# Attention sweep of a post-norm block: SP's order with the shift stored first, score products over 64 rows, values padded to 32 columns

**Trace summary.** The page is one execution under the profiler, slowest core; times in us unless marked ns, Lnnn a source line. Parts: engine busy times, 40 slices in busy tenths (PEclk is TensorE's granted clock), DMA queues, the critical chain, the costliest instruction groups (busy, mean ns, idle before and its releaser), DMA issues. The chain is left out here.

```text
span 5259.4 us, 84908 instructions
## 1 busy us (share of the span) xinstructions
PE 4551.8 (87%) x33339; PEld 2318.1 (44%) x33340; DVE 2952.6 (56%) x4409; ACT 2863.8 (54%) x5420; POOL 800.3 (15%) x693
## 2 busy tenths in 40 slices
PE   7517989999999999999999999999999999955484
PEld 4304444444444444444444444444444444444363
DVE  3215665656655666446546666666465655446544
ACT  4312665657665666446646666666476656710153
POOL 0000110111111111111101111111111111122375
PEclk8856786779876877557758788877587757976697
DMA  6665454445444444424434445444344444163255
GB/s 202 206 174 128 114 138 100 108 102 122 113 105 104 113 117 98 105 75 110 102 91 111 105 114 121 116 105 112 85 109 104 106 104 98 32 211 125 63 132 128
DMA packets 427067, 605.86 MB, mean 115 GB/s; under 512 B 33120, under 2 KB 373696, under 8 KB 406208
## 3 DMA queue, kind: packets, MB, share of 16 engines
q1 hardware_dynamic: 392352, 559.76, 42.4%
q0 software_dynamic: 13312, 20.98, 2.2%
q10 hardware_dynamic: 21024, 19.93, 1.2%
HBM read 358.49 MB, written 245.21 MB: 115 GB/s over the span
## 5 line engine op out<-in xcount | busy, mean ns | idle before, releaser
L258 ACT ACTIVATE a_probs<-a_ps_ring 128x512 f32<-128x512 f32 x4096 | 2295.1, 596 | 1541.2 <-PE a_ps_ring L384 1392.0
L322 DVE CUSTOM_DVE_ANT_1 a_s_win<-a_ps_b,a_bias_win 128x1024 f32<-128x1024 f32 x960 | 1175.9, 1225 | 939.8 <-PE a_ps_b L354 939.2
L316 DVE TENSOR_REDUCE a_maxima<-a_ps_a 128x1 f32<-128x1024 f32 x1024 | 1252.9, 1224 | 705.8 <-PE a_ps_a L354 630.1
L436 PE MATMUL a_ps_acc<-a_probs,a_v_head 128*17 128x256 f32 x16384 | 1615.6, 474 | 0.4 <-ACT a_probs L258 0.4
L384 PE MATMUL a_ps_ring<-a_q_st,a_ka 50*128 50x512 f32 (+3 forms) x2304 | 1058.9, 517 | 198.8 <-DMA a_q_st<-a_shift_lo 192.3
L234 POOL TENSOR_TENSOR a_s_win<-a_s_win,a_neg_max 128x1024 f32<-128x1024 f32 (+2 forms) x320 | 488.0, 1547 | 3625.4 <-DVE a_neg_max L331 3625.4
L384 PE MATMUL a_ps_ring<-a_q_st,a_kb 50*128 50x512 f32 (+3 forms) x2048 | 839.0, 465 | 0.0
L384 PEld LDWEIGHTS a_ps_ring<-a_q_st,a_ka 50*128 50x128 f32 x2304 | 486.0, 240 | 791.9 <-ACT a_probs L258 440.0
L354 PE MATMUL a_ps_a<-a_ka,a_q_st 48*128 48x512 f32 (+3 forms) x1664 | 752.7, 526 | 25.5 <-DVE a_maxima L316 25.4
L354 PE MATMUL a_ps_b<-a_kb,a_q_st 48*128 48x256 f32 (+3 forms) x1664 | 709.4, 436 | 0.8 <-DVE a_maxima L322 0.5
L384 PEld LDWEIGHTS a_ps_ring<-a_q_st,a_kb 50*128 50x128 f32 x2048 | 411.8, 223 | 481.2 <-ACT a_probs L258 293.8
(11 more groups left out here) (204 smaller groups left out, 2951.0 us busy)
## 6 DMA issues: line engine op xcount, KB each, us to landing
between_skew<-a_bias_rows SPq DMA_DIRECT2D x256, 512.0 KB, 6.5
a_bias_win<-between_skew SPq DMA_DIRECT2D x128, 512.0 KB, 4.1
a_bias_win<-between_skew SPq DMA_DIRECT2D x128, 384.0 KB, 3.7
a_ka<-between_ka_parts SPq DMA_DIRECT2D x128, 272.0 KB
a_q_st<-between_q_parts SPq DMA_DIRECT2D x128, 256.0 KB
a_kb<-between_kb_parts SPq DMA_DIRECT2D x128, 256.0 KB
a_ka<-between_ka_parts SPq DMA_DIRECT2D x128, 136.0 KB
between_q_parts<-p_parts SPq DMA_DIRECT2D x32, 512.0 KB
```

What stands on the lines that cost most here:

```text
L258: act.activation(probs[:, 4 * (n % 2) + c, :], ps_ring[unit % 3][:, :], ACT.Exp).then_inc(ring_used, 1)
L316: dve.tensor_reduce(maxima[buf][:, t, 0:1], ps_a[:, :], AX.X, ALU.max).then_inc(max_a, 1)
L322: dve.tensor_tensor_reduce(out=kept, in0=ps_b[:, :].rearrange("p (a w) -> p a w", a=2), in1=bias_win[:, 0:t + 2:t + 1, :], scale=1.0, scal ...
L436: last = pe.matmul(ps_acc[32 * c:32 * c + VW, cols], v_head[r % SLOTS][:, n, :], probs[:, 4 * (n % 2) + c, cols], start=n == 0 and half == ...
```

**Starting point.**

| | before |
|---|---|
| three runs | 5193.75, 5295.96, 5263.26 us; median 5263.26 us |
| profiled execution | 5261.15 us, span of the core 5259.4 us |
| mean granted TensorE clock | 0.741 |
| busy share of the span | PE 87%, PEld 44%, DVE 56%, ACT 54%, POOL 15% |
| 0 to 411 us (projections) | PE busy 193.00 us |
| 411 to 4604 us (attention) | PE busy 3983.12 us, 29616 matmuls, granted clock 0.74 |
| 4604 to 5259 us (merge, routing, experts) | PE busy 375.70 us |
| PE waiting for the store of shift_lo, in attention | 192.3 us in 29 waits, longest 10.9 us |
| PE's other waits in attention | 25.4 us for ps_a, 6.6 us issue, 1.6 us for ps_b |
| SP waiting for a write of the skew image | 2456.9 us in 252 waits, longest 25.3 us |

**Computes.**

```python
# layer 0: attention with a learned relative bias, then residual and layer norm
B, L, E, H, K = 4, 2048, 256, 16, 64        # D = E // H = 16
qh, kh, vh = split(q @ in_proj_weight.T + in_proj_bias)     # 64 (batch, head) pairs of 2048 x 16
scores = einsum('bhid,bhjd->bhij', qh / sqrt(D), kh)
bias_r = einsum('bhid,rd->bhir', qh / sqrt(D), rel_pe)
bias   = take_along_axis(bias_r, clip(j - i, -K, K) + K)    # one of 129 biases per (i, j)
attn   = softmax(scores + bias)
x = layernorm(x + (attn @ vh) @ out_w.T + out_b)
# layer 1: 8 experts, each takes its top 256 tokens of a batch, rotary attention among them,
# output scaled by the gate and scatter-added; then residual and layer norm
x = layernorm(x + experts(x))
```

**Patch.** There are three parts. First, SP's program order inside a step: the shift of the pair is stored before the last chunk of the bias image is waited for and read back; the first chunk is written between the loads for pass 1 and those for pass 2 and read behind them; the reading of the last chunk is left to the next step. Second, the products of both passes take all 64 rows of their half of the partitions, where they took 48 and 50; the added rows of the queries and keys are set to zero (or multiply a zero row) by memsets at the start, for which the first loads and the first products now wait. Third, the values are held 32 columns wide with zeros from column 17 on, and the product with the probabilities loads all 32.

```diff
--- before.py
+++ after.py
@@ -71,7 +71,7 @@
         ka = [sb(f"ka{j}", [P, LA], F32R) for j in range(SLOTS)]
         kb = [sb(f"kb{j}", [P, L], F32R) for j in range(SLOTS)]
         pe_st = sb("pe_st", [P, RB], F32R)
-        v_head = [sb(f"v_head{j}", [P, NT, VW], F32) for j in range(SLOTS)]
+        v_head = [sb(f"v_head{j}", [P, NT, 32], F32) for j in range(SLOTS)]
         bias_rows = sb("bias_rows", [P, NT, RB], F32)
         bias_win = sb("bias_win", [P, 1 + NT, CH], F32)
         s_win = sb("s_win", [P, 3 + 2 * NT, RB], F32)
@@ -91,6 +91,7 @@
 
         const_done = sem("const_done")
         zero_done = sem("zero_done")
+        values_zero = sem("values_zero")
         pe_loaded = sem("pe_loaded")
         loaded1 = [sem(f"loaded1_{j}") for j in range(SLOTS)]
         loaded2 = [sem(f"loaded2_{j}") for j in range(SLOTS)]
@@ -116,8 +117,8 @@
 
         block = ctx.enter_context(nc.Block())
 
-        rows1 = slice(0, KROWS)
-        rows2 = slice(64, 64 + KROWS + 2)
+        rows1 = slice(0, 64)
+        rows2 = slice(64, 128)
 
         @block.sync
         def _(sp):
@@ -137,13 +138,15 @@
                                      parts[bass.ds(s, 1), 0:n, :, :].rearrange("s a d l -> (s a d) l")).then_inc(loaded[j], 16)
 
             def load_pass1(s):
-                if s >= SLOTS:
+                if s < SLOTS:
+                    sp.wait_ge(ones_done, 6 * s + 6)
+                else:
                     sp.wait_ge(max_b, NT * (s - SLOTS + 1))
                 load_pair(s, 0, loaded1)
 
             def load_pass2(s):
                 if s < SLOTS:
-                    sp.wait_ge(ones_done, 2 * s + 2)
+                    sp.wait_ge(ones_done, 6 * s + 6)
                 else:
                     sp.wait_ge(ring_ready, RING[("exp", s - SLOTS + 2, LAG - 1, 3)] + 1)
                 load_pair(s, 64, loaded2)
@@ -151,7 +154,9 @@
             def load_values(s):
                 if s >= SLOTS:
                     sp.wait_ge(av_done, NT * (s - SLOTS + 1))
-                sp.dma_start(v_head[s % SLOTS][:, :, :], values[bass.ds(s, 1), :, :].rearrange(
+                if s < SLOTS:
+                    sp.wait_ge(values_zero, s + 1)
+                sp.dma_start(v_head[s % SLOTS][:, :, 0:VW], values[bass.ds(s, 1), :, :].rearrange(
                     "s p (n w) -> (s p) n w", w=VW)).then_inc(v_loaded[s % SLOTS], 16)
 
             def store_acc(s):
@@ -189,19 +194,24 @@
             def step(s):
                 if has_pair(s - 1):
                     store_shift(s - 1)
+                if has_pair(s) and s > 0:
+                    read_skew(s, NC - 1)
                 if has_pair(s + 2):
                     load_pass1(s + 2)
                 if has_pair(s + 1):
+                    write_skew(s + 1, 0)
                     load_pass2(s + 1)
-                for c in range(NC):
-                    if has_pair(s + 1):
+                    read_skew(s + 1, 0)
+                if has_pair(s - 2):
+                    store_acc(s - 2)
+                if has_pair(s + 1):
+                    load_values(s + 1)
+                    for c in range(1, NC):
                         write_skew(s + 1, c)
-                        read_skew(s + 1, c)
-                    if c == 0:
-                        if has_pair(s - 2):
-                            store_acc(s - 2)
-                        if has_pair(s + 1):
-                            load_values(s + 1)
+                        if c < NC - 1:
+                            read_skew(s + 1, c)
+                if 2 <= s < 2 + B:
+                    sp.dma_start(x_rows[s - 2, :, E:XR], turns).then_inc(turned, 16)
 
             load_pass1(0)
             load_pass1(1)
@@ -213,8 +223,6 @@
                 read_skew(0, c, first=True)
             for s in range(NH + 2):
                 step(s)
-                if 2 <= s < 2 + B:
-                    sp.dma_start(x_rows[s - 2, :, E:XR], turns).then_inc(turned, 16)
             sp.wait_ge(acc_stored, 16 * NC * NH)
             sp.wait_ge(turned, 16 * B)
 
@@ -222,6 +230,8 @@
         def _(pool):
             pool.memset(s_win[:, 2:2 + NT, :], 0.0).then_inc(const_done, 1)
             pool.memset(ident[:, :], 0.0).then_inc(const_done, 1)
+            for j in range(SLOTS):
+                pool.memset(v_head[j][:, :, :], 0.0).then_inc(values_zero, 1)
             pool.memset(bias_win[:, 1:1 + NT, RB:CH], 0.0).then_inc(const_done, 1)
             pool.wait_ge(const_done, 3)
             pool.affine_select(out=ident[:, :], in_=ident[:, :], compare_op=ALU.not_equal, fill=1.0, base=0,
@@ -302,7 +312,10 @@
         def _(dve):
             for j in range(SLOTS):
                 for keys in (ka[j], kb[j]):
+                    dve.memset(keys[32:64, :].bitcast(F32), 0.0).then_inc(ones_done, 1)
                     dve.memset(keys[96:128, :].bitcast(F32), 1.0).then_inc(ones_done, 1)
+                for row in (32, 96):
+                    dve.memset(q_st[j][row:row + 32, :].bitcast(F32), 0.0).then_inc(ones_done, 1)
             dve.memset(bias_win[:, 0, :], 0.0)
             dve.memset(bias_win[:, 1, 0:P // 2], 0.0)
             dve.memset(bias_win[:, NT, RB - P // 2:RB], 0.0)
@@ -342,6 +355,8 @@
             def pass1_bank(s, t, part):
                 j = s % SLOTS
                 out = ps_a if part < 2 else ps_b
+                if NT * s + t == 0 and part == 0:
+                    pe.wait_ge(ones_done, 6 * SLOTS)
                 if part % 2 == 0 and NT * s + t > 0:
                     pe.wait_ge(max_a if part < 2 else max_b, NT * s + t)
                 lhs = q_st[j][rows1, t * P:(t + 1) * P]
@@ -404,7 +419,7 @@
                 free_ring(unit)
                 out = ps_ring[unit % 3]
                 for h in range(2):
-                    last = pe.matmul(out[:, h * RB:(h + 1) * RB], q_st[j][rows1, (t + h) * P:(t + h + 1) * P], pe_st[rows1, :],
+                    last = pe.matmul(out[:, h * RB:(h + 1) * RB], q_st[j][0:KROWS, (t + h) * P:(t + h + 1) * P], pe_st[0:KROWS, :],
                                      start=True, stop=True)
                 last.then_inc(ring_ready, 1)
 
@@ -429,11 +444,12 @@
                 if half == 0:
                     pe.wait_ge(ring_used, RING[("exp", s1, t1, 3)] + 1)
                 if half == 0 and n == 0:
+                    pe.wait_ge(values_zero, SLOTS)
                     pe.wait_ge(v_loaded[r % SLOTS], 16 * (r // SLOTS + 1))
                     if r > 0:
                         pe.wait_ge(acc_kept, r)
                 for c in range(NC):
-                    last = pe.matmul(ps_acc[32 * c:32 * c + VW, cols], v_head[r % SLOTS][:, n, :], probs[:, 4 * (n % 2) + c, cols],
+                    last = pe.matmul(ps_acc[32 * c:32 * c + 32, cols], v_head[r % SLOTS][:, n, :], probs[:, 4 * (n % 2) + c, cols],
                                      start=n == 0 and half == 0, stop=n == NT - 1 and half == 1)
                 if half == 1:
                     last.then_inc(av_done, 1)
```

**Forecast.** The prediction took PE, paced by its granted clock, to bound attention; 5263 us less 790 for 22 gaps gone, plus 40 for memsets and wider values, gave about 4510, lowered to 4460 us, 8 times in 10 within 4250 to 4900.

**After the run.** New time over old: 0.872, so faster.

| | before | changed |
|---|---|---|
| runs | 5193.75, 5295.96, 5263.26 us | 4550.17, 4553.02, 4575.94 us |
| median | 5263.26 us | 4553.02 us |
| profiled execution, span | 5261.15 us, 5259.4 us | 4550.17 us, 4548.4 us |
| granted clock, whole span | 0.741 | 0.890 |
| attention | 4193 us, clock 0.74 | 3492 us, clock 0.93 |

The ratio is 0.872 (95% interval 0.857 to 0.887). It leaves out runs more than 1.5% above the fastest of their kernel, which count as slow (here 5295.96 us); the medians are over all runs, and where a kernel's runs lie wide apart the fastest is given too. The stretches are counted from the clock's record in the trace, here and in the experiments, without any that begins before 490 us.

The account below looks back on a forecast made before the run.

Parts of the forecast that it names:

- The forecast's own sum: Whole kernel: 5263 - 790 + 40, about 4510 us, before the last adjustment to 4460 us.
- the further 50 us taken off it: Whole kernel: from about 4510 to 4460 us, because the spread was said to lean to fewer gaps.
- the clock is what attention hangs on: Attention: PE busy 3983 of 4193 us, its pace set by the clock; about 1040 us hang on 29 gaps.
- a gap cost some 36 us in all: PE's waits for the shift in attention: 7 us idle each, the rest the slow stretch behind it.
- the 247 in 25 us: PE in attention: matmuls at clock 1.00, putting all 29,616 at 2998 us; 140 at 0.50.
- the 150 us that it allowed on top: Attention at full clock: 3150 us taken instead of 2998, for a cold first pair and short waits.
- 22 of 29 gaps gone: PE's waits for shift_lo: issuing the shift about 5 us earlier removes 22, at 36 us each 790 us less.
- The added rows change neither the columns streamed nor the count of instructions: Products of both passes in attention: the added rows got no term of their own in the sum.
- 40 us allowed for the memsets and the wider values: Costs set against the gain: about 15 us for added memsets, 25 us for wider values.
- The 15 us for the memsets: Added memsets: a cost of about 15 us, by estimate.
- The 25 us for the wider values: Value product, 16384 matmuls and 1615.6 us: wider values allowed 1 to 2% more.
- the way to a slower kernel that the forecast named: Gaps stay behind 512 KB writes; value loads add 20 ns to 16384 products, 330 us: 5590 us. Slower: chance 0.04.

**Why the prediction was right in the time and wrong in the mechanism.**

The prediction was 4460 us (4250 to 4900); the kernel took 4553.02 us. The direction and the size were right, two of the steps behind them were not: that most waits for the shift would be gone, and that the added rows would change nothing. The forecast's own sum gave 4510 us; the further 50 us taken off it went the wrong way.

**The main cause.** The time went down because TensorE (PE) spent far less of attention at the clock of 0.50 (1.2 GHz): 396 us instead of 2092 us. It was busy for 1994 us of these before and for 348 us now. In stretches of 5 us without idle time it starts on average 27.8 matmuls at 0.50 and 47.8 at 1.00 (2.4 GHz), so a busy microsecond at 0.50 loses 1 - 27.8/47.8 = 0.42 us. 1646 us fewer are worth 691 us, and shorter waits for the shift add 32 us; attention, from its first score product to its last product, became 720 us shorter. The slow stretches did not become fewer (27 before, 39 now): they became shorter, 10 us instead of 77 us on average. That comes from the 64 rows of the score products. With the products put back on 48 and 50 rows and all else of the change kept, the kernel took 5483 us (5242 us in its fastest run) and its stretches at 0.50 lasted 107 us on average; with the 64 rows and the memsets alone in the kernel before, it took 4815 us, with stretches of 11 us. Why added rows of zeros have this effect no run here shows.

**That the clock is what attention hangs on: right.** The prediction read, from a stretch at 1.00 and one at 0.50 that both showed PE busy without a break, that the gap between them had dropped the clock and that a gap cost some 36 us in all, 7 of them idle. In the traces of all eight kernels every stretch at 0.50 behind the first pair begins within a wait for the shift or at most 2.1 us behind it. With the average rate of 47.8 matmuls in 5 us in place of the 247 in 25 us that the forecast read from one window, attention's matmuls at the full clock would take 3098 us and not 2998; the 150 us that it allowed on top covered this. The Trainium skill's page "TensorE: Matmul & The Clock Gate", section "What's actually happening", states that the default is throttled and that activity releases the throttle. The trace agrees on the fall. On the return, PE's busy time alone does not account for it here: for 270 us of the kernel before it was busy for all 270.00 us, at a granted clock of 0.50. The same page of the Trainium skill, section "Seeing it yourself", warns that the clock's record in traces has been seen to be unreliable on trn2. Here the pace of the matmuls bears the record out: 1504 in those 270 us are 139 in 25 us, where a stretch at 1.00 has some 240.

**22 of 29 gaps gone: wrong.** The forecast put the gain on this: 22 gaps fewer at 36 us each, 790 us. The changed kernel has 51 waits for the shift, 160.1 us in all, where 29 waits took 192.3 us, and with the new order alone in the kernel before there were still 30. The forecast saw that the shift would be issued without waiting for the last chunk of the bias image to land. It counted too little on two things. SP is still late at the step's end, since it waits for the landing of the chunk before: in one pair the shift was ready at 2345.8 us and issued at 2351.96. And the shift is then issued directly behind a 512 KB write in the same queue; from the issue of its second store (shift_lo) to PE's start it takes 4.7 us, where it took 3.7 us (medians over the waits). That the write is what adds the 1 us is argued from the order of issue and not tested apart. A pair whose products run at the full clock is also over sooner, which would let it meet SP's chain more often: with the 64 rows and the old order there were 61 waits in 64 pairs, 6.3 us each, where the kernel before had 29. The order's real effect is on the size of a gap: put into the kernel before, it made a wait 2.9 us on average instead of 6.6; with the 64 rows and the value product on 17 columns, the waits took 182.2 us instead of 384.2 us.

**"The added rows change neither the columns streamed nor the count of instructions": true, and the wrong conclusion.** The sum gave the rows nothing. They left the pace at a given clock about as it was (in 5 us without idle time, 27.8 matmuls at 0.50 and 47.8 at 1.00 before, 27.3 and 47.5 in the changed kernel), and changed how long the clock stays low. A gap, its idle time and 0.42 of the busy time at 0.50 behind it taken together, cost (192 + 0.42 x 1994) / 29 = 35 us before, as the forecast had it, and costs (160 + 0.42 x 348) / 51 = 6 us in the changed kernel. The forecast of 790 us gained by fewer gaps came near the 720 us gained by shorter ones and shorter slow stretches by coincidence.

**What each part is worth.** By medians, the order alone took the kernel from 5195 to 4825 us (4702 us in its fastest run), and from 4815 to 4554 us beside the 64 rows. The rows alone took it from 5265 to 4815 us, and from 4825 to 4554 us beside the order. The gains do not add up, since both act on the cost of the same gaps.

**40 us allowed for the memsets and the wider values.** The 15 us for the memsets were an estimate without a row behind it; attention's first score product came at 399.5 us instead of 391.7 us, so about 8 us. The 25 us for the wider values were too much with the 64 rows, far too little without them. With the value product back on 17 columns the changed kernel took 4554.01 us against 4553.02. The weight load grew from 95 to 108 ns at the full clock and stayed hidden, so the way to a slower kernel that the forecast named (20 ns on each weight load, 330 us if none is hidden) did not come about. Without the 64 rows, the wider values and the memsets together cost 210 us under the old order (5475 against 5265 us). Beside the new order they cost 658 us by the medians (5483 against 4825 us) and 540 us fastest against fastest. This again goes through the clock: stretches at 0.50 of 115 us where they were 77 us. The pace in such a stretch was about the usual one (551 matmuls in 100 us, where the kernel before has 557), so the loads do not cost this directly. The memsets were not tried by themselves, so that the wider values are the cause is likely, since the memsets act at the start alone, but not shown; why they would hold the clock down longer stays open.

**What to carry to other kernels.**

Where a kernel is bound by TensorE, read the granted clock over stretches of 10 to 25 us, and behind each stretch at half clock look for the gap that began it and for how long it lasts: the two are separate levers. Here, under the old order, a gap cost 35 us with score products on 48 and 50 rows and 10 us with the same products on 64 rows, zeros in the added ones; under the new order it was 25 us and 6 us. The pace at a given clock changed by 3% at most. Padding of one operand can also have no effect or the opposite one, so each padding is worth a run of its own. Moving the small store on which PE waits ahead of a wait of the issuing engine, but leaving it behind a 512 KB write, took only about half of each gap away; putting it ahead of that write as well is the next thing to try, and was not tried here.

**What the runs showed of the hardware that was not expected.**

- TensorE can stay at the clock of 0.50 for hundreds of microseconds without being idle in the profile: 297 us in the kernel before, 270.00 of 270 us busy.
- Rows of zeros in the contraction change how long the clock stays low: with 64 rows instead of 48 and 50, all else alike, the mean stretch at 0.50 was 10 us instead of 107 us.
- Fifteen more columns of zeros in the stationary values, with the memsets at the start, went with the opposite where the score products have 48 and 50 rows (115 us mean instead of 77 us). The columns did nothing where the products have 64 rows (10 us instead of 9 us).
- A short wait can be enough for the clock to drop: 2.5 us in the changed kernel at 1393 us, 2.12 us in the kernel before at 3974 us. Others of 1.0 to 2.5 us did not drop it (values of 17 columns, new order and 64 rows).
- Where the clock stays low for long, the time of a kernel also scatters more: 5242 to 5611 us in four runs with the score products put back on 48 and 50 rows, 4702 to 4953 us with the order alone, but 4549 to 4560 us with order and rows. For the kernels with the wide scatter the sizes above hold only to some 100 us; the ranges of these two overlap neither with each other nor with that of the changed kernel.
